# The rest block's low-weight pass as four 64 by 64 tiles, with the rest unit between the two image products

## The diff under test

Before, a product is the sum of 14 terms, each a pass over 128 rows. The term `ul`, stack 0 has the low weights of tap 2 against the high values in rows 0 to 63 and against the low values in rows 64 to 127; the latter half is a low by low product. The new kernel takes this term out of `terms` (13 are left) and makes it in `corners`, for both chains of a stage: chain X from rows 0 to 63 of stack 0, shifted by 2, chain Y from rows 64 to 127 of stack 1 (the high values shifted by one, read with a shift of 1), each in tiles of 64 rows by 64 columns, two column tiles for each chain. It does so for the image products and again for the rest unit.

TensorE's order in a stage was X, Y, rest; it is X, rest, `corners`, Y. `corners` ends the sums of X and rest and opens those of Y. So X and rest are announced together, and Y last. ScalarE copies X, rest, Y in place of X, Y, rest, with some statistics moved among the copies; VectorE halves the rest unit before `low(k + 1, B)` and the image products after it.

```diff
--- before.py
+++ after.py
@@ -220,7 +220,7 @@
         UNIT_INC = [16, 16, 32]
         STEP_PRODUCTS = 3 * STAGES
         SUMS, CENTRED = 10, 8
-        TERMS = 3 * KX + KX + 2
+        TERMS = 3 * KX + KX + 1
         CREDIT = 16
 
         def u_parts(c, stage):
@@ -355,22 +355,25 @@
                     yield ua[:, 0, s, kx], parts(s, 1, kx)
                 for kx in range(KX):
                     yield ur[:, s, kx], stacks(s, 0, kx)
-                yield ul[:, s], stacks(s, 0, KX - 1)
                 yield us[:, s], stacks(s, 1, 0)
 
-            def paired(stage, chain, j, images, start):
+            def merged(chain, n, side):
+
+                return ps[side * REST:(side + 1) * REST, chain, 0:2 * n * WP]\
+                    .rearrange("p (i c) -> p i c", i=2)[:, :, 0:n * WP - 1]
+
+            def paired(stage, chain, j, images):
 
                 n, kp = TILES[j], j % 2
-                to = lambda side: ps[side * REST:(side + 1) * REST, chain, 0:2 * n * WP]\
-                    .rearrange("p (i c) -> p i c", i=2)[:, images, 0:n * WP - 1]
+                opens = stage == 0 and chain == AB_X and images.start == 0
                 for i, (lhs, rows_) in enumerate(terms(
                         stage, chain,
                         lambda s, part, kx: va[:, kp, images, part, s * n * WP + kx:(s + 1) * n * WP + kx - 1],
                         lambda s, which, kx: st[:, kp, images, which, s * n * WP + kx:(s + 1) * n * WP + kx - 1])):
                     for side in (0, 1):
-                        mm = nc.tensor.matmul(to(side), lhs[:, side * REST:(side + 1) * REST], rows_,
-                                              start=(start and i == 0), stop=(i == TERMS - 1),
-                                              skip_group_check=not (start and stage == 0 and images.start == 0))
+                        mm = nc.tensor.matmul(merged(chain, n, side)[:, images], lhs[:, side * REST:(side + 1) * REST],
+                                              rows_, start=(opens and i == 0),
+                                              stop=(chain == AB_Y and i == TERMS - 1), skip_group_check=stage > 0 or images.start > 0)
                 return mm
 
             def single(stage, j):
@@ -385,10 +388,31 @@
                              for i in (0, 1)]
                     for i_term, both in enumerate(zip(*sides)):
                         for i, (lhs, rows_) in enumerate(both):
-                            mm = nc.tensor.matmul(ps[i * REST:(i + 1) * REST, R_BANK + chain, 0:n * WP - 1],
-                                                  lhs[:, P:CH], rows_,
-                                                  start=(stage == 0 and i_term == 0), stop=(i_term == TERMS - 1),
-                                                  skip_group_check=stage > 0)
+                            nc.tensor.matmul(ps[i * REST:(i + 1) * REST, R_BANK + chain, 0:n * WP - 1],
+                                             lhs[:, P:CH], rows_, start=(stage == 0 and i_term == 0), stop=False,
+                                             skip_group_check=stage > 0)
+
+            def corners(stage, j, images_apart=False):
+
+                n, kp = TILES[j], j % 2
+                held = ((slice(0, REST), 0, KX - 1), (slice(REST, P), 1, KX - 2))
+                span = lambda s, kx: slice(s * n * WP + kx, (s + 1) * n * WP + kx - 1)
+                for chain, (rows_, which, kx) in enumerate(held):
+                    s = CHAINS * stage + chain
+                    apart = images_apart and chain == AB_X
+                    for images in ((slice(0, 1), slice(1, 2)) if apart else (slice(0, 2),)):
+                        for side in (0, 1):
+                            nc.tensor.matmul(merged(chain, n, side)[:, images],
+                                             ul[rows_, s, side * REST:(side + 1) * REST],
+                                             st[rows_, kp, images, which, span(s, kx)],
+                                             start=(stage == 0 and chain == AB_Y), stop=(chain == AB_X),
+                                             skip_group_check=stage > 0 or images.start > 0)
+                for chain, (rows_, which, kx) in enumerate(held):
+                    s = CHAINS * stage + chain
+                    for i in (0, 1):
+                        mm = nc.tensor.matmul(ps[i * REST:(i + 1) * REST, R_BANK + chain, 0:n * WP - 1],
+                                              ul[rows_, s, P:CH], st[rows_, kp, i, which, span(s, kx)],
+                                              start=False, stop=True, skip_group_check=stage > 0)
                 return mm
 
             pe.wait_ge(cleared, 1)
@@ -420,20 +444,21 @@
                             pe.wait_ge(weights_ready, stage + 1)
                         pe.wait_ge(copied[AB_X], STAGES * k + stage + 1)
                         if k == 0 and stage == 0:
-                            paired(stage, AB_X, j, slice(0, 1), True)
+                            paired(stage, AB_X, j, slice(0, 1))
                             pe.wait_ge(low_ready[B], k + 1)
                             pe.wait_ge(stacked[j % 2][1], STACK_INC)
-                            paired(stage, AB_X, j, slice(1, 2), False).then_inc(products, 1)
+                            paired(stage, AB_X, j, slice(1, 2))
                         else:
-                            paired(stage, AB_X, j, slice(0, 2), stage == 0).then_inc(products, 1)
+                            paired(stage, AB_X, j, slice(0, 2))
                         if (j, stage) == (2, 0) and not last:
                             average(n + 1, 0)
                         if (j, stage) == (2, 2) and not last:
                             average(n + 1, 1)
+                        pe.wait_ge(copied[R], STAGES * k + stage + 1)
+                        single(stage, j)
                         pe.wait_ge(copied[AB_Y], STAGES * k + stage + 1)
-                        paired(stage, AB_Y, j, slice(0, 2), stage == 0).then_inc(products, 1)
-                        pe.wait_ge(copied[R], STAGES * k + stage + 1)
-                        single(stage, j).then_inc(products, 1)
+                        corners(stage, j, images_apart=(k, stage) == (0, 0)).then_inc(products, 2)
+                        paired(stage, AB_Y, j, slice(0, 2)).then_inc(products, 1)
 
             for n in range(PAIRS):
                 body(n, last=n == PAIRS - 1)
@@ -522,9 +547,9 @@
             def copy_stage(stage, k, slot, j):
 
                 n = TILES[j]
-                act.wait_ge(products, STEP_PRODUCTS * k + 3 * stage + slot + 1)
+                act.wait_ge(products, STEP_PRODUCTS * k + 3 * stage + (3 if slot == AB_Y else 2))
                 if stage == 0:
-                    act.wait_ge(halved, 2 * k + slot // 2 + 1)
+                    act.wait_ge(halved, 2 * k + (1 if slot == R else 2))
                 else:
                     act.wait_ge(rowed[slot // 2], k + 1)
                 if slot != R:
@@ -567,37 +592,37 @@
                             for i in (0, 1):
                                 act.wait_ge(stacked[j % 2][i], STACK_INC * (4 * m + 2 * par + j // 2 + 1))
                             high(k + 1, R, par_n, jn)
+                        if stats == 2:
+                            sum_squares(p, p_par, B, 8)
                         copy_stage(0, k, AB_X, j)
+                        copy_stage(0, k, R, j)
                         if stats == 1:
                             sum_x(p, p_par, B, m + par, 2)
                         if stats == 2:
-                            sum_squares(p, p_par, B, 8)
+                            centre(p, p_par)
                         copy_stage(0, k, AB_Y, j)
-                        if stats == 2:
-                            centre(p, p_par)
-                        copy_stage(0, k, R, j)
                         if ahead:
                             high(k + 1, A, par_n, jn)
                         if stats == 2:
                             sum_squares(p, p_par, R, 9)
                             split_spreads(p)
                         copy_stage(1, k, AB_X, j)
+                        copy_stage(1, k, R, j)
                         if stats == 1:
                             sum_x(p, p_par, R, m + par, 4)
                             split_means(p)
                         copy_stage(1, k, AB_Y, j)
-                        copy_stage(1, k, R, j)
                         if ahead:
                             high(k + 1, B, par_n, jn)
-                        copy_stage(2, k, AB_X, j)
                         if stats == 2:
                             deviation(p)
+                        copy_stage(2, k, AB_X, j)
+                        copy_stage(2, k, R, j)
                         if stats == 1:
                             sum_squares(p, p_par, A, 7)
                         copy_stage(2, k, AB_Y, j)
                         if stats == 0:
                             sum_x(p, p_par, A, m + par, 0)
```

(7 more changed lines are left out.)

## The computation

```
x: (32, 192, 56, 56) f32; weight: (192, 192*9) f32; bias: (192,) f32
def _gn(v, G=32, eps=1e-5):              # groups of 6 channels, per image
    g = v.reshape(B_, G, C_ // G, H_, W_)
    m = mean(g, axis=(2, 3, 4)); s = var(g, axis=(2, 3, 4))
    return ((g - m) / sqrt(s + eps)).reshape(v.shape)
def conv(x, weight, bias):               # 3 x 3, padding 1, stride 1
    out = einsum('bkl,ok->bol', patches(pad(x)), weight) + bias[None, :, None]
    return out.reshape(B, 192, 56, 56)
return x + conv(_gn(x), weight, bias)
```

## Baseline

| | before |
|---|---|
| median of 3 runs | 1477.79 us |
| profiled execution | 1474.97 us, span 1473.2 us |
| PE (TensorE matmul) | 1398.6 us busy, 95%, 21676 instructions |
| PEld (weight loads, beside PE) | 1078.6 us, 73%, 21676 |
| DVE (VectorE) | 1346.2 us, 91%, 2420 |
| ACT (ScalarE) | 912.3 us, 62%, 1538 |
| POOL (GpSimd) | 146.8 us, 10%, 133 |
| chain that ended last | DVE 42%; ACT 20%; PE 14%; DMA 11%; issue 8%; SPq 4% |
| granted TensorE clock | nine tenths or more in all 40 slices, mean 0.999 |

### One profiled run, no edit

One profiled execution on the slowest core, in us unless ns is written; L12 is line 12 of the kernel. 1 busy time (PEld: TensorE's weight loads), 2 busy tenths in 40 slices (PEclk: granted clock), 3 DMA queues, 4 the chain that ended last, 5 costly groups with the idle time before them and its releaser, 6 DMA issues.

```text
span 1473.2 us, 49748 instructions
## 1 busy us (share of the span) xinstructions
PE 1398.6 (95%) x21676; PEld 1078.6 (73%) x21676; DVE 1346.2 (91%) x2420; ACT 912.3 (62%) x1538; POOL 146.8 (10%) x133
## 2 busy tenths in 40 slices
PE   1499999999999999999999999999999999999997
PEld 0377777777777777777777777877777777777776
DVE  7989999999989999899999989999999899999994
ACT  6266584856748476674947658385674947658442
POOL 1020020201102020020202002020010202002000
PEclk9999999999999999999999999999999999999999
DMA  6364748557375655838557475755738466474542
GB/s 188 115 160 121 215 122 232 130 169 200 98 237 134 192 150 134 226 98 247 137 172 187 103 221 134 207 145 142 233 85 254 129 179 170 121 221 116 134 112 90
DMA packets 85084, 237.99 MB, mean 162 GB/s; under 512 B 14720, under 2 KB 14848, under 8 KB 78720
## 3 DMA queue, kind: packets, MB, share of 16 engines
q1 hardware_dynamic: 84864, 234.79, 57.3%
HBM read 79.17 MB, written 77.07 MB: 106 GB/s over the span
## 4 chain that ended last, share of the span: by engine, by line
DVE 42%; ACT 20%; PE 14%; DMA 11%; issue 8%; SPq 4%; POOL 0%; ACTq 0%; DVEq 0%; POOLq 0%
PE ps L371 10%; DMA out<-xt 7%; ACT unread L466 6%; DVE va L706 6%; DVE xt L746 6%; DVE diff L671 6%; PE ps L388 4%; DVE vr L706 4%; DMA xt<-x 4%; DVE v L695 4%; ACT unread L450 4%; DVE v L693 3%; DVE v L697 2%; ACT va L519 2%; ACT prod L531 2%
## 5 line engine op out<-in xcount | busy, mean ns | idle before, releaser
L371 PE MATMUL ps<-va,ua 128*64 128x454 f16 (+2 forms) x6930 | 655.0, 334 | 30.1 <-DVE va L706 15.8
L371 PEld LDWEIGHTS ps<-va,ua 128*64 128x64 f16 x6930 | 384.2, 110 | 206.5 <-DVE va L706 16.3
L388 PE MATMUL ps<-va,ua 128*64 128x227 f16 (+1 forms) x6912 | 360.6, 249 | 0.3 <-ACT prod_r L536 0.3
L531 ACT ACTIVATE prod<-ps,unscale 128x336 f32<-128x336 f32 (+1 forms) x384 | 221.6, 581 | 216.5 <-PE ps L371 214.0
L388 PEld LDWEIGHTS ps<-va,ua 128*64 128x64 f16 x6912 | 311.9, 110 | 23.3 <-ACT prod_r L536 0.6
L371 PE MATMUL ps<-st,ur 128*64 128x454 f16 (+2 forms) x2310 | 260.2, 333 | 0.0
L536 ACT ACTIVATE prod_r<-ps,unscale 128x448 f32<-128x448 f32 (+1 forms) x192 | 112.1, 584 | 183.7 <-PE ps L388 183.3
L706 DVE SCALAR_TENSOR_TENSOR va<-v,rstd,va 128x1008 f16<-128x1008 f32 (+1 forms) x128 | 184.2, 1439 | 45.1 <-ACT va L519 45.1
L519 ACT ACTIVATE va<-v,rstd 128x1008 f16<-128x1008 f32 (+1 forms) x128 | 162.8, 1272 | 66.1 <-DVE v L699 66.1
L671 DVE TENSOR_TENSOR diff<-xt 128x896 f32<-128x896 f32 (+1 forms) x192 | 185.5, 966 | 0.3
L746 DVE SCALAR_TENSOR_TENSOR xt<-part,biases,xt 128x1792 f32<-128x1792 f32 (+3 forms) x128 | 183.7, 1435 | 0.1
(11 more groups left out here) (88 smaller groups left out, 1380.5 us busy)
## 6 DMA issues: line engine op xcount, KB each, us to landing
xt<-x SPq DMA_DIRECT2D x32, 1232.0 KB, 9.0
st<-vr SPq DMA_DIRECT2D x192, 171.1 KB, 3.4
out<-xt SPq DMA_DIRECT2D x64, 448.0 KB, 4.9
st<-vr SPq DMA_DIRECT2D x192, 128.4 KB, 3.6
out<-xt SPq DMA_DIRECT2D x64, 336.0 KB, 4.2
xt<-x SPq DMA_DIRECT2D x32, 616.0 KB, 12.6
out<-xt SPq DMA_DIRECT2D x64, 224.0 KB, 2.9
st<-vr SPq DMA_DIRECT2D x64, 171.0 KB, 3.9
```

The source lines that it names most:

```text
L371: mm = nc.tensor.matmul(to(side), lhs[:, side * REST:(side + 1) * REST], rows_, start=(start and i == 0), stop=(i == TERMS - 1), skip_grou ...
L388: mm = nc.tensor.matmul(ps[i * REST:(i + 1) * REST, R_BANK + chain, 0:n * WP - 1], lhs[:, P:CH], rows_, start=(stage == 0 and i_term == 0) ...
L531: nc.scalar.mul(prod[:, stage, slot, 0:2 * n * W].rearrange("p (t c) -> p t c", c=W), ps[:, slot, 0:2 * n * WP].rearrange("p (t c) -> p t ...
```

## Timing with the edit

Change in run time: +2.8%.

The changed kernel takes 1517.92 us (median of 4 runs, 1516.96 to 1518.05) where the kernel before takes 1476.09 us (median of 4): ratio 1.0276, 95% interval 1.0261 to 1.0291. It is 42 us slower.

The account below looks back on a forecast made before the run. TensorE was taken to set the pace, with VectorE's chain bounding the short steps after the change. Losses and savings cancelled to 0.0 us per image pair; 2 us added in all gave 1480 us, range 1448 to 1503.

Parts of the forecast that it names:

- TensorE sets the pace before the change: Steady part before the change: TensorE has no idle time in an 18.45 us three-tile-row step; a four-tile-row one takes 25.40 us.
- The short steps: Three-tile-row steps, with VectorE's chain behind Y: 19.45 us instead of 18.45 us, and about 20.7 us instead of 19.94 us.
- The step that failed: TensorE, one pass in 28 removed, four tiles side by side: 0.87 us off long steps, 0.66 us off short ones.
- The statistics step: Four-tile-row step with the averages, 25.40 us before: 0.87 us saved, later high parts of B may add up to 1 us.
- The base of the second step: The other short step of an image pair before the change: 19.94 us, already ending in a wait of 1.30 us.
- The sum: Net change per image pair, two short steps longer and two long ones shorter: 1.00 + 0.75 - 0.87 - 0.87 = 0.0 us.
- the case in which the long steps gain nothing: TensorE's four 64 by 64 tiles run two by two, so long steps save nothing: about 1506 us; no chance given.
- The 1435 us given for a VectorE with slack: VectorE's chain has slack counted as work, so short steps follow TensorE: about 1435 us; no chance of its own given.

## Review

### Why the prediction was wrong

The main cause of the loss is the order. The image product Y is now TensorE's last unit of a step, and VectorE's work from the rows of that product to the low part of image B for the step after, without which TensorE can't go on, is a chain of 18.5 us, as long as a short step (18.45 us). In the changed kernel it starts 0.9 us after TensorE's step ends instead of 0.7 us ahead, and the two short steps of an image pair grew by 1.24 and 1.15 us: 37.7 of the 41.9 us. The order alone, with no 64 by 64 tile in the kernel, takes 1520.33 us; the tiles alone, with the rest unit last and two of ScalarE's statistics moved, take 1480.44 us; before it was 1476 to 1479 us and with both 1517.92 us.

- TensorE sets the pace before the change: right for the first and the fourth step of an image pair. The second was already VectorE's, as a wait of 1.30 us ahead of the step after it said: with VectorE's addition of x left out for one image of two, the old kernel's second step fell from 19.55 to 18.48 us and its fourth stayed at 18.45 us. The third fell by 0.29 us. It is 0.89 us longer than the first, and the forecast put all of that down to the averages (small matmuls that TensorE makes there for the statistics); they take 0.60 us, and 0.29 us was waiting.
- The short steps: I forecast that the chain, no longer hidden, makes them 19.45 and about 20.7 us. They take 19.60 and 20.79 us. In the fourth step the chain starts 1.59 us later, is 0.26 us shorter and had 0.18 us to spare before, together 1.15 us, which is what the step grew by. Taking 1.0 us of work off this chain in the changed kernel, and none off TensorE, shortened each short step by 0.93 us and the kernel by 30.4 us.
- The step that failed: taking one pass of 28 out of TensorE's work saves 0.87 us in a long step and 0.66 us in a short one, which was to pay for the later chain. A long step without statistics fell from 24.51 to 24.38 us, so this term was 0.13 us and not 0.87. The four tiles do run side by side, as assumed: four matmuls of 454 columns lie within 0.39 us, where one of them lasts 0.378 us. What the sum lacked is a price for going to the tiles and back, a visit. In a long stage the last rest pass, the two tile passes and the way to the first pass of Y take 708.05 - 707.44 = 0.61 us; their pitches elsewhere (the time from one pass to the next: nine passes of 454 columns take 1.74 us, nine of 227 take 0.88 us) are 0.098, 0.194 and 0.098 us, 0.39 together. That is 0.22 us, and the weight loads show it as idle time of 0.17 and 0.27 us ahead of the tiles and behind them. With 0.02 us more on the first pass of Y it eats nearly all of the 0.29 us saved in a long stage and all of the 0.22 us in a short one (8.17 to 8.12 us, 6.16 to 6.17 us). A second visit in each stage, with the same matmuls, made a short stage 6.43 us and a long step 0.71 us longer, 0.24 us a stage. The Trainium skill (TensorEngine Tiling (Array Packing), Key Properties) says that changing the tiling mode, and not only the tile, drains TensorE. The trace agrees, with about 0.24 us for the way there and back.
- The statistics step: 25.40 - 0.87 us and up to 1 us of waits were forecast, 25.69 us was measured. The forecast expected the waits from later high parts of B. The one that the trace shows is another: 0.52 us for the copy of X, ahead of the third stage. That their sum stayed within the 1 us is no merit of the reason given.
- The base of the second step was mis-sized: I took 19.94 us from one image pair; its median is 19.55 us, its mean 19.37 us (18.83 to 20.14). The pair taken was one in which ScalarE's sum of x had waited 1.00 us for the load of x. That alone hid 0.4 us of loss for each pair or more.
- The sum: forecast 0.0 us for an image pair, measured -0.13 + 1.24 + 0.29 + 1.15 = 2.55 us. Of the difference, 0.74 us in each long step is the saving that the visit ate (1.48), 0.42 the statistics step's waits (0.29 and 0.13), 0.39 the base, 0.24 the chains. Times 16 it is 41 us, against 39.9 us summed over all pairs.
- The nearest I came was the case in which the long steps gain nothing, 1506 us, but I tied it to tiles that run two by two. The long steps did gain next to nothing, but the tiles ran four at a time and the visit ate the saving; and the range ended at 1503 us. The 1435 us given for a VectorE with slack don't come out of the forecast's own terms either, 1478 - 49 = 1429 us.

What stays open: about 2 us of the longer span lie outside the steps compared, nearly all in the last step and what follows it, and no run looked at them; nor was the new order tried with VectorE's rows of the rest unit ahead of those of the image products, which would tell how much of the loss a better order on VectorE gives back.

### What to carry to other kernels

When units of work change places, ask of each consumer when its input now comes and how long the chain behind it is: in the changed kernel VectorE, 89% busy, sets half of the steps, and TensorE, 92% busy, waits for it. A change of tile shape on TensorE has a price of its own (about 0.24 us there and back here), so a saving of one short pass has to be weighed against it, and the shapes gathered in one visit. Take the base of a step from all of them and not from one window, and look at what makes it vary: here it was whether a load had landed.

### What the runs showed of the hardware

Four matmuls of 64 by 64 tiles with 454 columns each ran side by side: they lie within 0.39 us, where one lasts 0.378 us. Going from tiles of 128 by 64 to 64 by 64 and back cost about 0.24 us, for passes of 454 and 227 columns and of 340 and 170 alike (0.23 to 0.26 us by the stages of two kernels). With the tiles and the old order, TensorE was 92% busy and waited once for 2.17 us in each of 15 image pairs. In 11 of them a granted clock of 0.50 (1.2 GHz) followed, and in the pair shown the first 18 matmuls of 454 columns of the next unit, which take 1.9 us elsewhere, took 3.23 us; the step with the wait took 29.0 us in these pairs and 27.35 us in the other four. With ScalarE's statistics moved, the wait was gone, the clock stayed at 0.999 over the span and the step took 25.01 us. The waits of about 1 us in the changed kernel were not followed by such a fall (mean clock 0.998).
